# Another order of the calls within a period, on the four compute engines of a cross-attention and mixture-of-experts kernel

### What does this kernel compute?

```python
def xattn(x_q, x_k, x_v, mask, ...):
    q, k, v = (heads(x @ W.T + b) for ...)          # 16 heads of 16 numbers
    scores = einsum('bhqd,bhkd->bhqk', q, k) / sqrt(Dh)
    scores = where(mask == 0, -1e9, scores)
    out = einsum('bhqk,bhkd->bhqd', softmax(scores), v)
    return merge(out) @ Wo.T + bo
def ffn(x, w_router, w1, b1, w2, b2):
    gate, eidx = top_k(softmax(xf @ w_router), 2)   # gates divided by their sum
    pos = cumsum(one_hot(eidx)) - 1                 # place in the expert's list
    keep = pos < C                                  # C = 768
    h = relu(expert_in @ w1 + b1)
    y = sum(gate * keep * (h @ w2 + b2)[eidx, pos])
x = x + xattn(layernorm(x), ctx, ctx, mask, ...)
x = x + ffn(layernorm(x), ...)
```

### What was edited?

The calls of a period stand in another order on all four engines. The list of units is written as `SPLIT` and `PLAIN`, with the same units in each as before, and the sizes that follow from it are the same numbers. Three waits change with the order: `scores` of piece m waits for the slot values of piece m - 4 (before, m - 5), `logits` waits for all maxima of piece i + 1, which share a PSUM bank with it, and for the slot values of the piece before, and the wait for `bo_ready` stands in period 1 in place of period 0. In the diff the first loop is POOL's; the last lines are PE's, after `turn_max` before and ahead of unit 5 after. No instruction is added to or taken from the sum of any engine's arithmetic.

```diff
+    SPLIT = (0, 2, 4, 6)
+    PLAIN = (1, 3, 5, 7)
+    NS, NF = len(SPLIT), len(PLAIN)
...
             for i in range(NM + 2):
                 n = i - 2
+                if n >= 1:
+                    picks(n - 1)
                 if n >= 0:
                     norm2(n)
                 if i + 3 < NM:
                     norm1(i + 3)
-                if n >= 0 and i < NM:
-                    running(n)
-                if n >= 1:
-                    picks(n - 1)
...
                 if n >= 1:
                     dispatch(n - 1)
-                if n >= 0 and i >= NM:
+                if n >= 0:
                     running(n)
...
                     if m >= 4:
                         pe.wait_ge(S["lg_copied"], m - 3)
-                    if m >= 5:
-                        pe.wait_ge(S["slot_ready"], m - 4)
+                    if m >= 4:
+                        pe.wait_ge(S["slot_ready"], m - 3)
...
                 pe.wait_ge(S["x2T_copied"], n + 1)
+                pe.wait_ge(S["max_ready"], PAIRS * min(n + 4, NM))
                 if n > 0:
-                    pe.wait_ge(S["lg_copied"], n)
-                if n >= NM - 2:
                     pe.wait_ge(S["slot_ready"], n)
...
-                if i == 0:
+                if i == 1:
                     pe.wait_ge(S["wr_loaded"], 16)
                     pe.wait_ge(S["bo_ready"], 1)
```

161 lines of the change are left out of this document (80 added, 81 removed).

### Where does the old version spend its time?

One profiled execution on the slowest core, in us unless ns is written; L12 is line 12 of the kernel. 1 busy time (PEld: TensorE's weight loads), 2 busy tenths in 40 slices (PEclk: granted clock), 3 DMA queues, 4 the chain that ended last, 5 costly groups with the idle time before them and its releaser, 6 DMA issues.

```text
span 554.1 us, 10225 instructions
## 1 busy us (share of the span) xinstructions
PE 474.3 (86%) x3757; PEld 444.1 (80%) x3757; DVE 284.8 (51%) x579; ACT 268.3 (48%) x507; POOL 234.0 (42%) x364
## 2 busy tenths in 40 slices
PE   5474989999898978515999999999999999999990
PEld 4353878787777857415999999999999999999990
DVE  3447274788775633211564563745537455465430
ACT  2225254466363541202866765567755577654520
POOL 4612021434744337473043643636436365363531
PEclk9879598999996865655999999999999999999995
DMA  8838289843273101213033341433414334131110
GB/s 259 199 109 265 78 229 279 218 115 123 88 210 115 49 30 48 68 67 117 1 122 101 129 133 39 159 116 141 130 29 165 114 113 147 27 97 38 48 38 1
DMA packets 51767, 63.07 MB, mean 114 GB/s; under 512 B 7515, under 2 KB 46474, under 8 KB 51598
## 3 DMA queue, kind: packets, MB, share of 16 engines
q1 hardware_dynamic: 36118, 41.10, 25.5%
q0 software_dynamic: 6144, 12.64, 6.9%
q10 hardware_dynamic: 9464, 8.79, 5.8%
HBM read 40.97 MB, written 25.72 MB: 120 GB/s over the span
## 4 chain that ended last, share of the span: by engine, by line
PE 59%; POOL 7%; issue 4%; DVE 3%; ACT 1%; DMA 1%; POOLq 0%; DVEq 0%; SPq 0%
PE ps L1161 16%; PE ps L1159 16%; PE ps L1160 16%; POOL expert_in L526 3%; PE ps L1441 2%; PE ps L1260 2%; PE ps L1285 1%; PE ps L1174 1%; PE ps L1304 1%; ACT rows L687 1%; POOL rstd L420 1%; POOL rows L515 1%; DMA xc<-expert_in 1%; DMA expert_in<-rows,sidx 0%; PE ps L1242 0%
## 5 line engine op out<-in xcount | busy, mean ns | idle before, releaser
L792 ACT ACTIVATE hf<-ps,bcol 128x256 f32<-128x256 f32 x192 | 80.0, 468 | 97.1 <-PE ps L1161 97.0
L1159 PE MATMUL ps<-wh,hh 128*128 128x256 f32 x384 | 109.5, 285 | 0.0
L1159 PE MATMUL ps<-xTh,wh 128*128 128x256 f32 x384 | 108.7, 283 | 0.0
L1161 PE MATMUL ps<-xTh,wl 128*128 128x256 f32 x384 | 108.6, 283 | 0.0
L1160 PE MATMUL ps<-xTl,wh 128*128 128x256 f32 x384 | 108.5, 282 | 0.0
L1161 PE MATMUL ps<-wh,hl 128*128 128x256 f32 x384 | 107.7, 280 | 0.0
L1160 PE MATMUL ps<-wl,hh 128*128 128x256 f32 x384 | 107.7, 280 | 0.0
L1110 DVE TENSOR_TENSOR hl<-hf,hh 128x512 fp32r<-128x512 f32 x96 | 66.6, 694 | 78.1 <-ACT hh L798 73.8
L575 POOL DMA_INDIRECT out<-yb,ctok x48 | 51.9, 1082 | 92.8 <-DVE yb L1125 84.3
L567 POOL DMA_INDIRECT acc<-out,ctok x48 | 69.3, 1444 | 37.4 <-issue 22.9
L1159 PEld LDWEIGHTS ps<-xTh,wh 128*128 128x128 f32 x384 | 73.9, 193 | 0.0
(11 more groups left out here) (163 smaller groups left out, 854.7 us busy)
## 6 DMA issues: line engine op xcount, KB each, us to landing
wraw<-in_L_ffn_w SPq DMA_DIRECT2D x16, 1024.0 KB
expert_in<-zrow ACTq DMA_DIRECT2D x6, 1032.0 KB, 7.6
xc<-expert_in SPq DMA_DIRECT2D x24, 258.0 KB
qs<-q_by_head SPq DMA_DIRECT2D x8, 768.0 KB, 5.9
q_by_head<-qh SPq DMA_DIRECT2D x16, 256.0 KB, 2.7
q_by_head<-ql SPq DMA_DIRECT2D x8, 256.0 KB, 3.8
out<-xs SPq DMA_DIRECT2D x4, 512.0 KB
xs<-in_x ACTq DMA_DIRECT2D x1, 1536.0 KB, 11.7
```

What stands on the lines that cost most here:

```text
L792: ins = a.activation(hf[:, i % 2, s * CH:(s + 1) * CH], ps[:, i, s * CH:(s + 1) * CH], ACT.Relu, bias=bcol[:, bass.ds(at(e * MT + 2 * i + ...
L1159: T.matmul(dst, sh, mh, start=first, stop=False)
L1161: return T.matmul(dst, sl, mh, start=False, stop=last)
```

### How long did it take before?

| | us |
|---|---|
| median of three runs | 553.75 |
| the runs | 552.66 to 555.41 |
| the profiled execution | 555.85 |
| its span | 554.1 |
| start of the periods on PE (first unit of the piece) | 41.3, 57.2, 80.8, 102.8, 122.4, 142.3, 163.7, 188.2 |
| last indirect DMA of the dispatch issued | 248.4 |
| first matmul of the expert stage | 257.1 |

### What was predicted before the run?

PE was taken as the limit in periods 3 and 4, with loss elsewhere in a few long waits and 1.2 GHz stretches. Savings by period summed to 30.3 us: 553.75 - 30.3 = 523.5 us, range 512 to 544.

### What happened to the run time?

Run time went down by 3.6%.

The new order takes **533.31 us** in the median of four runs (531.93 to 535.52); the kernel before took 553.2 us beside it. The ratio is **0.964** (95% interval 0.959 to 0.969). The forecast was 523.5 us: the direction and the range held, but a third of the forecast gain is missing. The profiled execution took 531.93 us with a span of 530.2, against 555.85 and 554.1 before, so the two traces lie 23.9 us apart and the medians 19.9. The steps are compared on the traces.

The account below looks back on a forecast made before the run.

Parts of the forecast that it names:

- three of the rivals: More gain than forecast, 515 us (chance 0.10); clock falls again, 536 (0.20); new waits replace the old, 544 (0.12).
- Periods 0 and 1: `bo_ready` wait leaves period 0, 6.2 us less; period 1 then stays at 2.4 GHz, 18.0 us, 5.6 less.
- Periods 3 and 4: Units between the scores cover DVE's maxima; a period takes 18.8 us, 0.8 and 1.1 less.
- The handover to `turn_o`: Steady period: `turn_o` needs the second `sum_o` and `divide_o` behind maximum 2, 0.4 us late.
- The loop through POOL: `norm2` ahead of the dispatch, ready about 4 us into the period instead of 13, so `normal2` no longer waits.
- Period 2: `scores` waits 2.9 us for the bounce of q; period takes 21.3 us in place of 22.0, 0.7 less.
- The rival of the falling clock: Waits bring half clock: 6.8 us once in periods 1 to 3, period 6's 6.0 not gained; 536 us, chance 0.20.
- Periods 5 and 6: `rest` covered, period 5 19.4 us, 2.0 less; maximum 0 earlier, period 6 18.5 us, 6.0 less.
- The rule on DVE and POOL: `running` on POOL, beside DVE's `rest_p 3` and `rest`, held up to 2.2 us in periods 5 and 6, and PE too.
- Period 7: No scores; PE work 13.5 to 14 us at full clock, period taken as 15.0, 6.6 less.
- The end: Little PE work; 38.3 us with half clock, 3 to 4 less with full; 1.3 less taken.
- The rival of new waits: Loops through POOL at 20 to 21 us a turn, periods 3 to 6 as before; 544 us, chance 0.12.

Follow-up runs that it names:

- the kernel of the late maxima: New order with DVE's maxima back behind `rest_p` 0 and `sum_o` 0, and `divide_o` 1 behind the fourth maximum and `split_max`: 539.21 us, ratio 0.9619.
- three edits: New order with `rest` in period 8, clears respread with b2_b loaded last, and `running` ahead of the dispatch in period 7: 527.41 us, ratio 0.9434.
- `rest` moved alone: New order with both `rest` of DVE moved from the ends of periods 4 and 5 into period 7: 527.67 us, ratio 0.9475.
- the clears off the bounce: New order with clears 0 to 3 at starts of periods 1 and 2, 4 and 5 at period 2's end, b2_b last: 535.86 us, ratio 0.9579.
- the last kernel: Kernel with `rest`, clears and `running` edits, but clear 4 beside 5 at period 2's end and `running` ahead of dispatch in period 3 too: 526.25 us, 0.9406.
- `running` first in all periods: Kernel with `rest`, clears and `running` edits, but `running` ahead of the dispatch in periods 2 to 7, not 7 alone: 535.45 us, ratio 0.96.
- POOL undone: New order with `running(n)` ahead of `dispatch(n-1)` on POOL again up to period 7, picks still first: 536.73 us, ratio 0.9634.

### Why was the prediction right, and where it was off?

The time fell as forecast and lies in 512 to 544, a wide range that takes in three of the rivals; it is outside the 518 to 530 that the forecast kept for its own case (0.50), and the last dispatch was issued at 225.1, not near 218. The terms beside the traces, in us saved by period:

| | 0 | 1 | 2 | 3 | 4 | 5 | 6 | 7 | end | sum |
|---|---|---|---|---|---|---|---|---|---|---|
| forecast | 6.2 | 5.6 | 0.7 | 0.8 | 1.1 | 2.0 | 6.0 | 6.6 | 1.3 | 30.3 |
| traces | 6.4 | 4.8 | -1.9 | 1.9 | 2.2 | -1.6 | 2.9 | 3.0 | 4.2 | 21.9 |

Another 1.0 lies ahead of period 0 and 0.9 in the expert stage, which together are the 23.9 between the spans. That the sum comes within 8.4 us is in part luck: four periods together brought 12.9 us less than forecast (2, 5, 6 and 7), while periods 3 and 4 and the end brought 5.1 more. That the medians lie only 19.9 apart is the choice of the two executions: the one before was 2.7 above the median beside it, the one after 1.4 below.

- **Periods 0 and 1** held, within 0.8 us. Unit 0 of piece 1 started at 49.66, in a trace that began its loop 1 us earlier. The text gave the whole of it to the wait for `bo_ready`. The runs showed that to be half the reason: that edit alone is worth nothing, since `stats1` was the next hold (and period 3 lost the rest), and with it the kernel before comes to 0.981. The clock of period 1 was forecast at 1.00 and was 0.91: it fell for 3.4 us from 53.1 on, with no wait over 0.3 us in that period. The question of what is late next was asked, and answered for the new order only, where `stats1` stood early.
- **Periods 3 and 4** were better than booked. 18.35 us was taken for PE's own work, a bound from below. It was the busy time of the earlier trace rows, and that had part of the waits in it: the matmul of 0.27 us ahead of each wait counts in full, where the next one starts after 0.11 in a stretch without waits. With three waits that is 0.5 of the 0.65 us by which 18.35 exceeds 17.70. The text also read three waits of 0.44 for the maximum; the trace of before has two, and as third one of 0.36 of `turn_o` for `o`. All three are gone in the new order. That the new order on PE covers the maxima fits with this and with the kernel of the late maxima; what moving DVE's calls back costs, 3 us a period, came through `o`. The handover to `turn_o`, thought 0.4 late, did not show.
- **The loop through POOL** opened as laid out: `norm2` was ready at 113.7 in period 4, 3.6 us in. That it mattered for periods 3 and 4 is not shown.
- **Period 2** had the forecast wait for the bounce, 4.03 us for 2.9. The term failed in its price: the wait was booked bare, while a stretch of 6.8 us at half clock came with it, 4.5 us of it behind the wait. 4.03 + 2.25 is 6.3, and 17.6 + 6.3 is the 23.9. The rival of the falling clock had exactly this place, with a price of 6.8 where 2.2 came, and was given 0.20.
- **Periods 5 and 6** failed in size. The rule on DVE and POOL was written down with up to 2.2 us, and "that is in my terms": it was not, in full. Measured were 2.41 and 2.81 of wait, and behind each 6.8 us at half clock, together 5.8 and 6.2. With `rest` away, period 5 took 17.4 (three edits) and period 6 took 16.8 (`rest` moved alone), 5.6 and 4.8 less; so for period 6 that sum is 1.4 too high. The sign of being wrong that the text gave, a wait for `run` ahead of the positions, is what came.
- **Period 7** was given full clock without a reason for it. The clock was 0.72 as before, from 176.0 on for 10.2 us, with no wait of over 0.3 us ahead of it in that period. Why it falls there, and not in the kernels with `rest` moved and with three edits, stays open. The size at full clock was right: with the three edits the period took 14.8 at 1.00, against the forecast 15.0. The term took for granted a clock that this kernel did not have.
- **The end** gained 4.2 with the clock still at 0.58, so the two cases of the text (38.3 with half clock, 3 to 4 less with full) were not the right ones. It was not tested.

The rival of new waits (544) named the right kind of thing in the wrong place, a slow loop through POOL in every period. With the 12.8 us of "the clock falls again" the text would have said 536, and the measured time is nearer to that than to the forecast.

### What carries over to other kernels?

A wait of PE in a tuned pipeline often costs more than its length, so book it with the loss of clock seen behind such waits in the trace of the same kernel, as a case with a chance of its own, and do not take the busy time of a period that has waits in it for the bound from below. When a reorder makes an engine faster, look at what this engine or its neighbours will issue earlier: here clears from ACT's queue slid ahead of a load that PE waits for. Look too at where a hold goes that an edit removes: of the edits made alone on the new order, only `rest` moved gained (some 9 us), the clears off the bounce gave back in period 4 6.7 us of the 11.3 that periods 2 and 3 gained, and in the last kernel 5.9 us came back behind period 7. Small operations of POOL on the way to PE belong where DVE has no long instruction with two inputs in SBUF; which place for `rest` is best was not found, since periods 7 and 8 both had a cost.

### What did the runs show of the hardware?

- **How much clock a wait costs.** In the new order and its variants, wait of PE, and the stretch at 1.2 GHz that came with it in the clock records: 1.17 us, 3.4 and 6.8; 1.22, 3.4 and 6.8; 1.58, 6.8; 2.04, 3.4; 2.37, 3.4; 2.41, 6.8; 2.69, 3.4; 2.81, 6.8; 3.25, 6.8; 4.03, 6.8; 4.72, 6.8; 4.9, 10.2; 6.33, 10.2; 9.96, 13.7; 13.72, 17.1. In the kernel before and its two variants 1.33, 1.85, 2.31 and 5.75 us had 13.7 each, 3.35 had 10.2, 1.24 and 1.32 had 6.8. But the wait alone does not decide it. Waits of 1.30 (the kernel before, at 147.56), 1.55 (the wait for `bo_ready` moved), 1.56 (`running` first in all periods) and 1.23 us (POOL undone) had no stretch at all, and stretches came without a wait of over 0.3 us ahead of them in their period: 3.4 us in period 1 of the new order, 10.2 in its period 7. One wait of 1.96 us stands ahead of period 0 in every kernel: behind it two had 10.2 us, one 3.4, the other eleven none.
- **DVE against POOL.** Beside `rest` (2.28 us, 128x2048, two inputs in SBUF) an addition of 128x8 on POOL took 2.78 us in place of 0.22, a subtraction of 128x4 2.51 in place of 0.20, and the first issue of an indirect DMA in a dispatch 2.88 in place of 1.10. This is what the Trainium skill says in "GPSIMD Engine Reference", Key points, of VectorE instructions with two SBUF inputs; the trace agrees, and adds that the issue of a DMA is held too. A `rest_p` (0.68 us) holds POOL as well, but for less: the addition of 128x8 beside one took 0.57 at 189.61. That this would make a period 20 to 21 is refuted by the 17.70 of periods 3 and 4.
- **Two DMA queues beside each other.** With a clear of 1032 KB issued 1 us ahead of a load, the load's packets started at 70.4, when nearly all of the clear's had (95% by 70.3, the last at 71.5). A load issued 1.2 us ahead of two clears (85.07 against 86.27) had its packets from 86.1 to 90.4 and theirs from 89.4 on. But where a clear was issued only 0.33 us ahead of the load (`rest` moved), the packets of both ran side by side, the load's from 69.8 to 78.1. The time to landing was 5.3 to 6.5 us in nearly all loads with no clear ahead (7.8 once, with one issued 0.4 us behind), 8.3 to 10.4 with one issued up to 2.9 us ahead, 12.3 and 13.0 with two. The Trainium skill says in "DMA: Bandwidth & Descriptors", Queues, rings and completion order, that an engine takes turns between queues packet by packet. The trace with the two issues 0.33 us apart agrees with that; in those with issues 1 us apart the transfers lie nearly one behind the other, and why is not shown.
